# A graph network of two layers: x1 transposed through DRAM and VectorE instead of TensorE, the second layer one turn later

## The diff under test

- x1 of graphs 6 to 28 is written to a DRAM buffer by ScalarE's queue, read back in tiles of 32 rows by SyncE's queue, and transposed by VectorE into `ta_ps`. The other graphs keep TensorE's transposes.
- The 256 features of a contraction are dealt to the two depth blocks by even and odd, not by halves; `x` tiles are then read in pieces of 64 elements, and the weights are loaded to match.
- From graph 8 (DEEP) the second layer runs in turn k for graph k-3 and ends in turn k+1, so `at`, `g`, `x1t` and `y2` get one more slot.
- The u product is ahead by two from graph 9 (before: from graph 6), and SI goes by DMA from graph 11 (before: from graph 7). The store of SI moves from SyncE's to ScalarE's queue.
- The variance of the second layernorm of graphs 6 to 30: sums come with the second sum on VectorE, in two pieces, and squares from ScalarE, in place of VectorE's statistics.
- The order of the last turns changes, and the last `at_lo` goes from VectorE to GpSimd.

```diff
-    TAIL = GRAPHS - 3
-    SWITCH = STEADY + 2
-    BY_DMA = SWITCH + 2
+    DEEP = STEADY + 5
+    BY_DMA = DEEP + 3
+    TILED, TILED_END = DEEP - 2, GRAPHS - 3
+    SQUARES, SQUARES_END = TILED, GRAPHS - 1
...
-    x_tiles = x_in.rearrange("g (q a) (d c b) -> g c a d q b", a=TILE, b=TILE, c=P // TILE)
+    x1_rows = nc.dram_tensor("x1_rows", [2, N, D], f32).ap()
+    x_tiles = x_in.rearrange("g (q a) (c f) -> g c a q f", a=TILE, c=P // TILE)
+    x1_tiles = x1_rows.rearrange("g (q a) (c f) -> g c a q f", a=TILE, c=P // TILE)
...
+            def load_x1_tiles(c):
+                if tiled(c):
+                    sp.wait_ge(s_x1[c % 2], x1_landed(c))
+                    if tiled(c - 2):
+                        sp.wait_ge(v_x1tiles, done_x1_tiles(c - 2))
+                    for t in range(TRANSFERS):
+                        sp.dma_start(x1s[t * TILE:(t + 1) * TILE, c % 2],
+                                     x1_tiles[c % 2, t]).then_inc(s_x1s[c % 2], 16)
...
+            def store_x1(c):
+                if tiled(c):
+                    act.wait_ge(a_x1, done(c))
...
+                    act.dma_start(x1_out[c % 2], x1[:, c % 4]).then_inc(s_x1[c % 2], 16)
+
+            def second_squares(c):
...
+                    for b in range(NB):
+                        nc.scalar.activation(squares[:, b], y2[:, c % 2, b], ACT.Square, bias=sum2[:, c % 2, b:b + 1], scale=-float(D),
+                                             accum_out=squares2[:, c % 2, b:b + 1]).then_inc(a_squares, 1)
...
+                    if by_squares(c):
+                        for b in range(NB):
+                            last = nc.vector.scalar_tensor_tensor(y2[:, c % 2, b], ag_bank(c)[:, b, 0:D], 0.0, x1[:, c % 4, b],
+                                                                  ALU.max, ALU.add, accum_out=sum2[:, c % 2, b:b + 1])
...
+            def transpose_x1(c):
+                if tiled(c):
+                    dve.wait_ge(s_x1s[c % 2], x1_landed(c, TRANSFERS))
+                    nc.vector.transpose(ta_ps[:].rearrange("p k (q a) -> p q k a", a=TILE),
+                                        x1s[:, c % 2].rearrange("p q (b k) -> p q k b", k=DB)).then_inc(v_x1tiles, 1)
```

The new loop body on VectorE and on TensorE:

```diff
+            def deep_iteration(k):
+                transpose_x1(k - 3)
+                degree_inverse(k - 4)
+                aggregate(k - 4)
+                low_x1(k - 3)
+                second_sum(k - 4)
+                edge_weights(k)
+                hops(k - 1)
+                first_sum(k - 1)
+                first_statistics(k - 1)
+                low_g(k - 3, 0)
+                transpose_adj(k + 2)
+                low_g(k - 3, 1)
+                transpose_x(k + 4)
+                low_u(k + 2)
+                row_inverse(k)
+                inner_hop(k)
...
+            def deep_iteration(k):
+                vh_product(k)
+                ev_product(k - 1)
+                go_product(k - 3, 0)
+                go_product(k - 3, 1)
+                u_product(k + 2)
+                eu_product(k)
+                ag_product(k - 3)
```

More of the change, by code:

```diff
@@ L21, in build, with tiled, later @@
     STEADY = 3
-    TAIL = GRAPHS - 3
-    SWITCH = STEADY + 2
-    BY_DMA = SWITCH + 2
+    DEEP = STEADY + 5
+    BY_DMA = DEEP + 3
+    TILED, TILED_END = DEEP - 2, GRAPHS - 3
+    SQUARES, SQUARES_END = TILED, GRAPHS - 1
     x_rows = x_in.rearrange("g (b p) d -> g p b d", p=P)
     out_rows = out.rearrange("g (b p) d -> g p b d", p=P)
-    x_tiles = x_in.rearrange("g (q a) (d c b) -> g c a d q b", a=TILE, b=TILE, c=P // TILE)
+    x1_rows = nc.dram_tensor("x1_rows", [2, N, D], f32).ap()
+    x_tiles = x_in.rearrange("g (q a) (c f) -> g c a q f", a=TILE, c=P // TILE)
     adj_tiles = adj_in.rearrange("g (q a) (d c b) -> g c a d q b", a=TILE, b=TILE, c=P // TILE)
+    x1_tiles = x1_rows.rearrange("g (q a) (c f) -> g c a q f", a=TILE, c=P // TILE)
+    x1_out = x1_rows.rearrange("g (b p) d -> g p b d", p=P)
     def here(c):
         return 0 <= c < GRAPHS
+    def tiled(c):
+        return TILED <= c < TILED_END
+    def later(k, since, behind):
+        if k < since:
+            return k - behind
+        return k - behind - 1 if k > since else -1
     def done(c):
@@ L50, in si_landed, with by_squares, done_squares, done_mv2 @@
         return 16 * ((c - BY_DMA) // 2 + 1)
+    def by_squares(c):
+        return SQUARES <= c < SQUARES_END
+    def done_squares(c):
+        return NB * (c - SQUARES + 1)
+    def done_mv2(c):
+        return (c + 1) if c < SQUARES else (SQUARES + c - SQUARES_END + 1)
+    def x1_landed(c, transfers=1):
+        return 16 * transfers * ((c - TILED) // 2 + 1)
+    def done_x1_tiles(c):
+        return (c - TILED + 1)
+    def done_x1t(c):
+        return (c + 1) if c < TILED else (TILED + c - TILED_END + 1)
     def done_tiled(c):
@@ L135, in build @@
         s_adj = [sem(f"s_adj{i}") for i in range(2)]
+        s_x1 = [sem(f"s_x1{i}") for i in range(2)]
+        s_x1s = [sem(f"s_x1s{i}") for i in range(2)]
         s_res = [sem(f"s_res{i}") for i in range(2)]
@@ L215, in iteration @@
                 load_x_tiles(k + 6)
+            def deep_iteration(k):
+                spread_si(k + 1)
+                load_x1_tiles(k - 2)
+                load_x(k + 1)
+                load_adj_tiles(k + 4)
+                load_x_tiles(k + 6)
+                store(later(k, DEEP + 1, 3))
             def load_wk(i):
-                sp.dma_start(wk[:, i], wk_in[i].rearrange("(b p) d -> p b d", p=P)).then_inc(s_wk[i], 16)
+                sp.dma_start(wk[:, i], wk_in[i].rearrange("(p k) d -> p k d", k=DB)).then_inc(s_wk[i], 16)
             load_x(0)
@@ L240, in _ @@
             load_adj_tiles(6)
-            for k in range(STEADY, LAST):
+            for k in range(STEADY, DEEP):
                 iteration(k)
-            store(LAST - 3)
-            store(LAST - 2)
-            store(LAST - 1)
+            for k in range(DEEP, LAST):
+                deep_iteration(k)
+            for c in range(LAST - 4, LAST):
+                store(c)
             for b in range(NB):
@@ L265, in _ @@
                 nc.gpsimd.memset(u_lo[:, slot, :, D:D + ONES].bitcast(f32), 0.0).then_inc(g_ones, 1)
-            nc.gpsimd.memset(g_hi[:, :, D:D + ONES].bitcast(f32), 1.0).then_inc(g_ones, 1)
-            nc.gpsimd.memset(g_lo[:, :, D:D + ONES].bitcast(f32), 0.0).then_inc(g_ones, 1)
-            gp.wait_ge(g_half, 3)
+            for slot in range(2):
+                nc.gpsimd.memset(g_hi[:, slot, :, D:D + ONES].bitcast(f32), 1.0).then_inc(g_ones, 1)
+                nc.gpsimd.memset(g_lo[:, slot, :, D:D + ONES].bitcast(f32), 0.0).then_inc(g_ones, 1)
+            gp.wait_ge(g_half, 4)
             def low(dst, src, hi, finished):
@@ L345, in iteration @@
                 add_bias(k)
-                if k < SWITCH:
+                low_xt(k + 2)
+                if k < DEEP - 1:
+                    low_at(k)
+            def deep_iteration(k):
+                low_e(k)
+                deviation_first(k - 1)
+                normalise_second(later(k, DEEP + 1, 3))
+                low_v(k)
+                add_bias(k)
+                if k == DEEP:
                     low_xt(k + 2)
-                if k >= SWITCH - 1:
-                    low_xt(k + 3)
-                low_at(k)
+                low_xt(k + 3)
+                low_at(k - 1)
             gp.wait_ge(s_bk, 16)
@@ L371, in _ @@
             low_at(2)
-            for k in range(STEADY, TAIL):
+            for k in range(STEADY, DEEP):
                 iteration(k)
[L374 to L383, removed]
+            for k in range(DEEP, LAST):
+                deep_iteration(k)
             add_bias(LAST)
             deviation_first(LAST - 1)
+            normalise_second(LAST - 4)
             low_at(LAST - 1)
+            deviation_first(LAST)
             normalise_second(LAST - 3)
-            deviation_first(LAST)
+            low_at(LAST)
             normalise_second(LAST - 2)
@@ L510, in iteration, with first_deep_iteration, second_deep_iteration, deep_iteration @@
                 high_g(k - 2, 0)
-                if k <= SWITCH:
-                    score_sums(k + 1)
-                    high_u(k + 1)
+                score_sums(k + 1)
+                high_u(k + 1)
                 high_g(k - 2, 1)
-                if k >= SWITCH:
-                    score_sums(k + 2)
-                    high_u(k + 2)
                 normalise_first(k - 1)
[L519 to L522, removed]
+                high_xt(k + 2)
                 high_v(k)
-                high_x1(k - 1)
+                if k < DEEP - 1:
+                    high_x1(k - 1)
+                else:
+                    store_x1(k - 1)
+            def first_deep_iteration(k):
+                exponentials(k)
+                high_e(k)
+                copy_xw(k)
+                score_sums(k + 1)
+                high_u(k + 1)
+                normalise_first(k - 1)
+                store_x1(k - 1)
+                high_v(k)
```

(200 more changed lines are left out.)

217 lines of the change are left out of this document (121 added, 96 removed).

## The computation

```python
Xw = X @ Wv + bv;  sj = Xw @ aw[:d, 0];  si = Xw @ aw[d:, 0]
e = leaky_relu(sj[:, None, :] + si[:, :, None] + ab[0], 0.2)
alpha = A * exp(e)
transition = alpha / (sum(alpha, -1, keepdims=True) + 1e-12)
H = X @ Wk[0] + bk[0] + (T @ X) @ Wk[1] + bk[1] + (T @ T @ X) @ Wk[2] + bk[2]   # T = transition
x1 = layernorm(X + relu(H))
agg = (A @ x1) / max(sum(A, -1), 1e-6)
out = layernorm(x1 + relu(concat([x1, agg], 2) @ W.T))
```

## Where the time went without the edit

| | before |
|---|---|
| median of 3 runs | 408.72 us |
| the profiled execution, its own time | 410.48 us |
| its span in the trace | 408.7 us |
| TensorE matmuls (PE) busy | 395.1 us, 97% |
| VectorE (DVE) busy | 334.8 us, 82% |
| ScalarE (ACT) busy | 270.1 us, 66% |
| GpSimd (POOL) busy | 307.0 us, 75% |
| statistics L645 on VectorE | 126 times, mean 416 ns |
| DMA moved | 38.44 MB in 157120 packets, 136211 of them under 512 B |

### One profiled run, no edit

How to read it: one execution, slowest core, us unless ns; L and a number is a source line. 1 busy time by engine, 2 the same in 40 slices (tenths; PEclk the granted TensorE clock), 3 DMA queues, 4 the chain that set the end, 5 groups by cost and what they waited for, 6 DMA issues and landing times.

```text
span 408.7 us, 8113 instructions
## 1 busy us (share of the span) xinstructions
PE 395.1 (97%) x2491; PEld 352.5 (86%) x2491; DVE 334.8 (82%) x895; ACT 270.1 (66%) x555; POOL 307.0 (75%) x490
## 2 busy tenths in 40 slices
PE   7999999999999999999999999999999999999983
PEld 4888999888899999889989988999998889888772
DVE  3588888689888888888888889888888888887886
ACT  3657678476777667677766677776667677766541
POOL 1146687788888888888888888888888888876463
PEclk9999999999999999999999999999999999999998
DMA  7755455155545545545345455445445634321002
GB/s 187 140 90 107 79 114 112 33 113 115 92 92 94 113 91 106 116 87 121 82 104 94 104 111 113 91 94 115 77 106 107 116 68 92 63 56 37 26 27 77
DMA packets 157120, 38.44 MB, mean 94 GB/s; under 512 B 136211, under 2 KB 156820, under 8 KB 157078
## 3 DMA queue, kind: packets, MB, share of 16 engines
q1 hardware_dynamic: 156656, 37.67, 45.5%
q10 hardware_dynamic: 422, 0.27, 0.2%
HBM read 29.50 MB, written 8.41 MB: 93 GB/s over the span
## 4 chain that ended last, share of the span: by engine, by line
PE 83%; issue 4%; POOL 3%; POOLq 3%; ACT 3%; DVE 2%; DMA 1%; ACTq 0%
PE vh_ps L953 30%; PE go_ps L953 29%; PE u_ps L953 11%; PE e_ps L953 10%; PE ta_ps L961 4%; POOLq L279 1%; DMA wv<-in_L_gnn_Wv 1%; POOLq L277 1%; POOL xw L320 1%; POOL res L336 1%; ACT x L491 1%; ACT xw L429 0%; ACT z L419 0%; DVE score_scratch L624 0%; DVE et L722 0%
## 5 line engine op out<-in xcount | busy, mean ns | idle before, releaser
L468 ACT ACTIVATE xwx<-go_ps 128x256 f32<-128x256 f32 x60 | 23.1, 384 | 50.3 <-PE go_ps L953 50.1
L271 POOL TENSOR_TENSOR v_lo<-v,v_hi 128x512 fp32r<-128x512 f32 x30 | 39.0, 1301 | 18.3 <-ACT v_hi L396 18.2
L278 POOL TENSOR_TENSOR ln_rstd<-ln_var,minus_half 128x2 f32<-128x2 f32 x63 | 44.4, 704 | 9.0
L645 DVE BATCH_NORM_STATS2 bn<-y 128x6 f32<-128x256 f32 x126 | 47.1, 416 | 1.0
L320 POOL TENSOR_TENSOR xw<-xw,bias 128x512 f32<-128x512 f32 x32 | 41.8, 1305 | 3.7 <-ACT xw L429 3.7
L953 PE MATMUL vh_ps<-w_lo,xt_hi 128*128 128x512 f32 x128 | 43.4, 420 | 0.3 <-DVE v L801 0.3
L271 POOL TENSOR_TENSOR xt_lo<-xt,xt_hi 128x512 fp32r<-128x512 f32 x30 | 38.9, 1299 | 4.9 <-ACT xt_hi L396 4.9
L617 DVE TENSOR_TENSOR u_lo<-u_ps,u_hi 128x512 fp32r<-128x512 f32 x32 | 22.0, 687 | 24.9 <-ACT u_hi L396 24.9
L271 POOL TENSOR_TENSOR at_lo<-at,at_hi 128x512 fp32r<-128x512 f32 x31 | 40.2, 1297 | 1.8 <-ACT at_hi L396 1.8
L953 PE MATMUL vh_ps<-w_hi,xt_lo 128*128 128x512 f32 x128 | 40.2, 395 | 0.0
L953 PE MATMUL vh_ps<-w_hi,xt_hi 128*128 128x512 f32 x128 | 40.2, 394 | 0.0
(11 more groups left out here) (159 smaller groups left out, 1214.9 us busy)
## 6 DMA issues: line engine op xcount, KB each, us to landing
x<-in_x SPq DMA_DIRECT2D x32, 256.0 KB, 2.8
adjs<-in_adj SPq DMA_DIRECT2D x128, 64.0 KB, 3.2
result<-res SPq DMA_DIRECT2D x31, 256.0 KB, 3.8
xs<-in_x SPq DMA_DIRECT2D x120, 64.0 KB, 2.9
si_all<-si_rows SPq DMA_DIRECT2D x25, 128.0 KB, 4.0
wk<-in_L_gnn_Wk SPq DMA_DIRECT2D x3, 256.0 KB, 5.2
wcat<-in_L_gnn_W SPq DMA_DIRECT2D x1, 512.0 KB, 4.5
si_rows<-scores SPq DMA_DIRECT2D x25, 1.0 KB, 3.8
```

The source lines that it names most:

```text
L271: nc.gpsimd.tensor_tensor(dst, src, hi.bitcast(f32), ALU.subtract).then_inc(finished, 1)
L278: nc.gpsimd.tensor_tensor(ln_rstd[:, layer], ln_var[:, layer], minus_half[:], ALU.pow)
L468: nc.scalar.activation(xwx[:, c % 2, b], go_bank(c)[:, b, D:2 * D], ACT.Copy)
L645: nc.vector.bn_stats(bn[:, b], y[:, b])
```

## Expected

TensorE was taken to bound the kernel where the change acts. The sum was 408.7 - 8.1 + 0.7 - 1 + 2 - 1.5 = 400.8 us, stated as 400.5 us, range 397 to 405; faster 0.88, same 0.04, slower 0.08.

## Measured

The edit cost 0.66% of the run time.

The changed kernel took 411.39 us (median of 4 runs, 411.19 to 412.12) beside 408.65 us (408.52 to 409.07) for the kernel before, a ratio of 1.0066 with a 95% interval of 1.0051 to 1.0082. It is slower by 2.7 us. The profiled execution took 412.12 us with a span of 410.2 us; the span of before was 408.7 us, so the two traces differ by 1.5 us. That is less than the 2.7 us of the medians, because the profiled execution of the kernel before was a long one of its kind (410.48 us).

A forecast was written before the change was run, and what follows sets the result against it.

The forecast's parts named there:

- The four transposes of x1 taken off TensorE in 23 graphs: At the end of a turn, four x1 transposes of 0.35 us leave TensorE for 23 graphs: 8.1 us saved, all on the path.
- a new wait for v: Without the transposes that covered it, the next vh product waits some 0.1 us for VectorE's v, about 2 us in all.
- VectorE has room enough: Added work lies on engines with room, if barely; VectorE's work about even, near 88% busy in a turn of some 11.5 us.
- The second layer of the last graphs now comes later and fills part of that: From 386 to 398 us TensorE idles 2.2 us; the later second layer fills part, saving about 1.5 us.
- the last chain from 398 us on stays: At the kernel's end, the last chain from 398 us on was to remain unchanged.
- A step behind the wrong wait: Slower case, chance 0.08: tiled x1 late or a step misplaced on VectorE or ScalarE; 23 turns lose 0.5 us, about 412 us.
- SI by TensorE for four more graphs: TensorE's stretch of broadcasting SI lengthens by four graphs, two transposes each: 4 x 0.17 = 0.7 us added.
- the waits of the transposes for x1: TensorE's transposes wait 1.7 us for x1 from ScalarE; these mostly go with the transposes, say 1 us saved.

## Afterwards

### Why the prediction was wrong

In what follows a turn is one round of the loop, in which each engine works on several graphs at once. x1 is the output of a graph's first layer; its second layer is two products on TensorE, go (x1 by the weights) and ag (the neighbours' share). u, v and vh belong to the first layer, and SI is a score per node that TensorE broadcasts in the early turns. Turns 8 and 9 are the switch, in which the second layer falls back by one turn.

The forecast was 400.5 us, faster; the kernel took 411.39 us against 408.65 us, slower. The main cause is one misplaced step: in turn 9, the first that runs the second layer a turn later, VectorE and ScalarE prepare the transposed x1 only after their work on u, which TensorE makes just before it needs that x1. TensorE waited 3.65 us and then ran the next product in 4.43 us and not 2.79 us, at a lower granted clock. With that step alone moved to the head of the turn the kernel took 406.33 us, 5.1 us less and faster than before (ratio 0.9937). That is still 5.8 us over the forecast. The other half of the miss is the end of the kernel: the forecast had it 1.5 us shorter, and it became 3.71 us longer.

The forecast's sum was 400.8 us, and the trace of the changed kernel spans 410.2 us. The 9.4 us between them, term by term (the traces' column is the kernel after less the kernel before):

| part | forecast, us | traces, us | off by |
|---|---|---|---|
| start to turn 8 (SI) | +0.7 | -3.12 | -3.82 |
| turn 9, the misplaced step (21.16 us, and 15.72 with it moved) | none | +5.44 | +5.44 |
| turns 8 and 9, the rest | none | +1.93 | +1.93 |
| turns 10 to 30 (transposes, v, x1) | -8.1 + 2 - 1 | -6.46 | +0.64 |
| turn 31 to the end | -1.5 | +3.71 | +5.21 |
| sum | | | +9.40 |

Point by point:

- **The four transposes of x1 taken off TensorE in 23 graphs, 23 x 0.35 = 8.1 us, less about 2 us for a new wait for v.** Right. Turns 10 to 30 last 241.29 us against 247.75 us, a turn 11.51 us against 11.79. The wait for v that the transposes had covered is 0.07 us a turn where 0.1 had been said. VectorE has room enough (129.55 us busy of 150), and so has the DMA: its share rose from 0.49 to 0.70 in that stretch without a wait of TensorE.
- **"The second layer of the last graphs now comes later and fills part of that, about 1.5 us; the last chain from 398 us on stays."** This step failed, in its mechanism and in its sign. The forecast booked the later second layer as a filler of idle time at the end, and left out where it is taken from. Turn 8 has no go and no ag product, 2.80 + 1.45 = 4.25 us of work less, but the turn is shorter by 1.96 us only (9.83 against 11.79): of the missing 2.3 us, 1.6 us are a wait of TensorE for v. The go and ag products come back at the end, with the transposes of one more x1 (three there, two before). From turn 31 to TensorE's last pair of matmuls its gaps did fall, from 2.52 to 0.88 us (24.68 us less 22.16 busy, 27.03 us less 26.15 busy), so the filling is real, 1.64 us of it. But its busy time there rose by 3.99 us, and so the stretch is 2.35 us longer. The last chain did not stay either: behind TensorE's last product another 1.36 us were added. In a kernel with the whole change except the trip through DRAM, and with the misplaced step mended, the time was 413.02 us beside 409.32 us, and its trace has the loss in the same place: turns 10 to 30 as before, 3.64 us more from turn 31 to the end. That the deferred products cause it is read from these figures; no run changes the second layer alone, without the new order of the last turns.
- **The turns of the switch themselves had no term in the sum.** The forecast priced the new loop in its steady state and the end. A step behind the wrong wait was named, but as a risk spread over all turns, "0.5 us late in each of 23 turns", about 412 us. That this figure lies near the measured 411.39 us is chance: the transposed x1 was late in none of turns 10 to 30, and in one turn alone 5.4 us were lost. The diff had it: the body for that turn has another order than the loop's own, with the transposed x1 behind u.
- **SI by TensorE for four more graphs, 0.7 us, and the waits of the transposes for x1, 1 us less.** Small. The start to turn 8 is 3.12 us shorter, 2.35 of it in turn 5, which lost its second u product (12 matmuls, 1.45 us; turn 9 has it now) and with it some waiting. About 1 us lies ahead of turn 0, where traces of one and the same program differ as much. The waits of the transposes for x1 from 60 to 390 us, 1.7 us, all went, but 0.9 us of them had been counted once more in the idle time from 386 to 398 us that the later second layer was to fill.

How the 1.36 us behind the last product come about is read from the timeline of the kernel after and was not tested. On VectorE and ScalarE the second-last graph's sums and squares stand ahead of the last graph's, and on GpSimd its inverse deviation:

```profile
401.75 0.42 DVE L841 SCALAR_TENSOR_TENSOR y<-go_ps,x 128x256 f32<-128x256 f32 x1
...
402.72 0.49 ACT L609 ACTIVATE squares<-y,sum 128x256 f32<-128x256 f32 x1
...
404.43 0.70 POOL L347 TENSOR_TENSOR ln_rstd<-ln_var,minus_half 128x2 f32<-128x2 f32 x1
...
405.69 0.19 POOL L355 TENSOR_SCALAR ln_var<-squares_last_sum 128x1 f32<-128x1 f32 x1
406.02 0.55 POOL L357 TENSOR_TENSOR ln_rstd<-ln_var,minus_half 128x1 f32<-128x1 f32 x1
```

GpSimd works from 403.83 to 405.46 us on the second-last graph, while the squares of the last one are there at 404.08 us; it takes them up at 405.69, 3.99 us after the start of TensorE's last pair. In the kernel before that step comes 2.65 us after it, at 404.21 us:

```profile
404.21 0.19 POOL L286 TENSOR_SCALAR ln_var<-squares_last_sum 128x1 f32<-128x1 f32 x1
```

The difference is 1.34 us of the 1.36.

### What to carry to other kernels

Price a change of a software pipeline's depth in three places: the steady turn, the turn in which the depth changes, and the end. Work that is deferred leaves a hole where it was, and if the engine cannot run ahead in that hole, since another chain holds it (here v, 1.6 us), the deferred work comes on top at the end, as far as idle time there does not take it in (here 1.64 us against 3.99 us). Read the special turn's program as closely as the loop's: for each product, look at which engine prepares its operand, and whether that engine's list has something ahead of it that itself waits for the product just before.

### What the runs showed of the hardware

One wait of TensorE cost half as much again after it had ended. TensorE had worked at the upper level of its clock, then stood idle for 3.65 us (120.83 to 124.48). Its first two pairs of matmuls still came 0.54 us apart, at a granted clock of 1.00 and then 0.87; the next ones came 0.85 us apart, 0.43 us a matmul of 512 columns, at 0.50, until the clock was at its upper level of 2.4 GHz again, and this cost 1.64 us. With an idle stretch of 2.3 us, in the kernel that did not send x1 through DRAM, the same product was slow as well, 4.27 us. The idle stretches of 1.6, 1.5 and 0.7 us just before were followed by no such loss when the wait behind them was taken away: the product then took 2.79 us at a clock of 1.00. Whether the long wait would have the same effect without them no run here tells.

The Trainium skill, in the page "TensorE: Matmul & The Clock Gate", part 1, gives 426.7 ns from start to start of matmuls with 512 columns at 1.2 GHz. By that rule the slow matmuls here ran at the lower level, and the trace agrees with 0.85 / 2 = 0.43 us and a granted clock of 0.50. For the upper level it gives 215.7 ns; here twelve such matmuls took 2.80 us, 233 ns each, and the measurement decides.

In the changed kernel VectorE's 32x32 transposes of x and of x1 both read every second element. The one of x1 writes to PSUM and took 0.72 us on the mean of 23; the one of x writes to SBUF and took 0.69 us on the mean of 30. With plain rows into SBUF it took 0.70 us in the kernel before.
